# Half of the old tiles combined beside the last projections, attention turned by DMA transposes

### Which function is being tuned?

```python
xn = layernorm(x)                              # x: 32 x 2048 x 1024
q, k, v = split(einsum('bsh,oh->bso', xn, W_qkv))
attn = softmax(q k^T / sqrt(1024))
s = (attn v) W_out^T
f = xn + sum over the top 2 of 8 experts of cw_e * (relu(xn W1[e] + b1[e]) W2[e] + b2[e])
out = x + s * silu(f)
```

### What does the change do?

- Old tiles 0 to 3 are combined beside the projections of batch 2 and tiles 12 to 23 beside those of batch 3; the others (4 to 11, 24 to 31) in the loops, one for every two own tiles.
- Every buffer of the combining has two places (N of batch 2 and M are used up by then; batch 3's M and N are loaded into another region), gathers are issued up to two tiles ahead, except for the normalised x of own tiles, which has one.
- VectorE adds x in place of GpSimd.
- In batches 2 and 3 the attention weights are turned by one DMA transpose for each query tile (128x2048, issued by ACT, SBUF to SBUF) in place of 16 PE transposes and two ACT copies.
- The first token gathers of the experts are issued 16 weight casts earlier.

```diff
 # ACT
+            def turn_attn(b, qt):
+                n = b * QT + qt
...
+                    s.wait_ge(t_c, 2 * n)
+                s.wait_ge(a_ex, 4 * n + 4)
+                s.dma_start_transpose(attnT[:, :].rearrange("p (k q) -> p k q", k=QT),
+                                      attn_sb[:, :]).then_inc(d_at, 16)
+            def normal_old(o):
+                if o >= 2:
+                    s.wait_ge(v_of, 3 * (o - 2) + 1)
...
+                s.wait_ge(d_xo[o % 2], 16 * (o // 2 + 1))
+                s.activation(old_x[o % 2], xa[:, o % 2, :], AF.Identity, ...).then_inc(a_fo, 1)
+            def tanh_old(o):
+                s.wait_ge(v_os, 2 * o + 2)
+                s.activation(old_x[o % 2], old_yA[o % 2], AF.Tanh, scale=0.5).then_inc(a_to, 1)
             for b in (2, 3):
                 for n in range(32):
                     queries(b, n)
...
+                    if b == 3 and n % 5 == 3 and n < 30:
+                        tanh_old(12 + n // 5)
+                        normal_old(13 + n // 5)
                 exps(b, 0)
                 for n in range(32):
                     values(b, n)
...
+                    if b == 2 and n in (7, 13, 20):
+                        o = {7: 1, 13: 2, 20: 3}[n]
+                        tanh_old(o)
+                        normal_old(o + 1)
+                    if b == 3 and n % 5 == 3 and n < 30:
+                        tanh_old(18 + n // 5)
+                        normal_old(19 + n // 5)
...
-                evict_attn(b, 0)
+                turn_attn(b, 0)
                 for qt in range(QT):
                     i = (b - 2) * QT + qt
+                    o = old_beside(i)
+                    tanh_own(i)
+                    if i % 2 == 0:
+                        tanh_old(o)
                     if qt < QT - 1:
                         exps(b, qt + 1)
                     if i < 2 * QT - 1:
+                        normal_own(i + 1)
+                    if i % 2 == 1 and o < 2 * QT - 1:
+                        normal_old(o + 1)
                     if qt < QT - 1:
-                        evict_attn(b, qt + 1)
+                        turn_attn(b, qt + 1)
 # SP
+            def x_old(o):
...
+                    q.wait_ge(d_oo[o % 2], 16 * (o // 2))
+                q.dma_start(out=xa[:, o % 2, :], in_=x_d[...]).then_inc(d_xo[o % 2], 16)
+            def store_old(o):
+                q.wait_ge(v_of, 3 * o + 3)
+                q.dma_start(out=out_d[...], in_=xa[:, o % 2, :]).then_inc(d_oo[o % 2], 16)
...
+                    for o in OLD_P[3]:
+                        store_old(o)
+                        if o < 23:
+                            x_old(o + 2)
+                        load_s(o + 2)
 # VectorE
+            def old_sum(o):
+                f = old_yA[o % 2]
+                v.wait_ge(a_fo, o + 1)
+                v.wait_ge(d_yao[o % 2], 16 * (o // 2 + 1))
+                v.scalar_tensor_tensor(f, f, cwA[:, o:o + 1], old_x[o % 2], ALU.mult, ALU.add).then_inc(v_os, 1)
...
+                v.scalar_tensor_tensor(f, old_yB[o % 2], cwB[:, o:o + 1], f, ALU.mult, ALU.add).then_inc(v_os, 1)
+            def old_end(o):
+                f = old_yA[o % 2]
+                v.wait_ge(a_to, o + 1)
+                v.scalar_tensor_tensor(f, old_x[o % 2], 1.0, f, ALU.add, ALU.mult).then_inc(v_of, 1)
...
+                v.tensor_mul(f, f, s_sb[:, o % 2, :]).then_inc(v_of, 1)
...
+                v.tensor_add(xa[:, o % 2, :], xa[:, o % 2, :], f).then_inc(v_of, 1)
...
+                    old_sum(12)
+                    for o in range(12, 23):
+                        if o == 17:
+                            row_max(3, 0, (0, 1, 2, 3))
+                        old_sum(o + 1)
+                        old_end(o)
+                    old_end(23)
 # PE
-                attn_transposes(b, 0)
                 for qt in range(QT):
                     if qt < QT - 1:
                         scores(b, qt + 1)
                     context(b, qt, 0)
                     context(b, qt, 1)
-                    if qt < QT - 1:
-                        attn_transposes(b, qt + 1)
```

More of the change, by code:

```diff
@@ L96, in build_program @@
         wv_r, wo_r = blk(R[1][:, 0:8192]), blk(R[1][:, 8192:16384])
-        M_r = [blk(R[2][:, 0:8192])] * 2 + [blk(R[0][:, 0:8192])] * 2
-        N_r = [blk(R[2][:, 8192:16384])] * 2 + [blk(R[0][:, 8192:16384])] * 2
+        M_r = [blk(r[:, 0:8192]) for r in (R[2], R[2], R[0], R[1])]
+        N_r = [blk(r[:, 8192:16384]) for r in (R[2], R[2], R[0], R[1])]
         xf = [fm(R[4]), fm(R[3]), fm(R[1]), fm(R[3])]
@@ L123, in build_program, with old_beside @@
               for p in (xa[:, 2, :], xa[:, 3, :], oldf[:, :], xa[:, 0, :])]
+        mh = R[0][:, 0:8192].bitcast(F32).rearrange("p (n h) -> p n h", n=4)
         nh = R[0][:, 8192:16384].bitcast(F32).rearrange("p (n h) -> p n h", n=4)
-        ownf, own_yA, own_yB, old_yA = (nh[:, i, :] for i in range(4))
-        old_yA = [old_yA, xntm[:, :, :].rearrange("p n h -> p (n h)").bitcast(F32)]
-        old_yB = spare[:, :].bitcast(F32)
+        old_x = [oldf[:, :], mh[:, 0, :]]
+        old_yA = [xntm[:, :, :].rearrange("p n h -> p (n h)").bitcast(F32), mh[:, 1, :]]
+        old_yB = [spare[:, :].bitcast(F32), mh[:, 2, :]]
+        own_x, own_yA, own_yB = nh[:, 0, :], [mh[:, 3, :], nh[:, 1, :]], [nh[:, 2, :], nh[:, 3, :]]
+        OLD_P = {2: range(0, 4), 3: range(12, 24)}
+        def old_beside(i):
+            return (4 if i < QT else 24 - QT // 2) + i // 2
         top8 = oldf[:, 0:512].rearrange("p (t e) -> p t e", t=NT)
@@ L158, in build_program @@
         sems = lambda name, n: [sem(f"{name}{i}") for i in range(n)]
-        p_set, p_ao, p_aw = sem("p_set"), sem("p_ao"), sem("p_aw")
+        p_set = sem("p_set")
         d_wq, d_wk, d_wv, d_wo, d_gw = (sem(n) for n in ("d_wq", "d_wk", "d_wv", "d_wo", "d_gw"))
@@ L168, in build_program @@
         d_w1, d_w2, d_b1, d_b2 = sems("d_w1", 2), sems("d_w2", 2), sems("d_b1", 2), sems("d_b2", 2)
[L169 to L172, removed]
+        d_xt, d_at = sems("d_xt", 4), sem("d_at")
+        d_yao, d_ybo, d_yaw, d_ybw = (sems(n, 2) for n in ("d_yao", "d_ybo", "d_yaw", "d_ybw"))
+        d_xo, d_xw, d_oo, d_ow = (sems(n, 2) for n in ("d_xo", "d_xw", "d_oo", "d_ow"))
         t_mf, t_lt, t_g, t_q, t_v = (sem(n) for n in ("t_mf", "t_lt", "t_g", "t_q", "t_v"))
@@ L184, in build_program @@
         v_oh, v_id = sem("v_oh"), sem("v_id")
-        v_y, v_co, v_cw = sem("v_y"), sem("v_co"), sem("v_cw")
+        v_y, v_os, v_of, v_cw, v_ow = (sem(n) for n in ("v_y", "v_os", "v_of", "v_cw", "v_ow"))
         Y_STORES = [len(range(s, NST, 4)) for s in range(4)]
@@ L306, in pool @@
                 cast(i)
-                if i == 14 * NE - 1:
+                if i == 12 * NE - 1:
                     g.wait_ge(v_d, D_ALL)
@@ L335, in rows @@
                 gather(dst, y_d, pos_i[:, k, tile:tile + 1], s)
[L337 to L360, removed]
@@ new lines, in old_second, with old_first, own_second @@
+            def old_second(o):
+                if o >= 2:
+                    g.wait_ge(v_os, 2 * (o - 2) + 2)
+                rows(old_yB[o % 2], 1, o, d_ybo[o % 2])
+            def old_first(o):
+                if o >= 2:
+                    g.wait_ge(v_of, 3 * (o - 2) + 3)
+                rows(old_yA[o % 2], 0, o, d_yao[o % 2])
+            def own_second(i):
+                if i >= 2:
+                    g.wait_ge(v_cw, 5 * (i - 2) + 2)
+                rows(own_yB[i % 2], 1, 2 * QT + i, d_ybw[i % 2])
@@ new lines, in own_first @@
+            def own_first(i):
+                if i >= 2:
+                    g.wait_ge(v_ow, i - 1)
+                rows(own_yA[i % 2], 0, 2 * QT + i, d_yaw[i % 2])
+            old_first(0)
+            old_second(0)
+            old_second(2)
+            old_first(2)
+            g.wait_ge(t_q, 96)
+            old_first(1)
+            old_second(1)
+            for o in range(3, 6):
+                old_second(o)
+                old_first(o)
+            g.wait_ge(t_v, 96)
+            for i in range(2):
+                own_first(i)
+                own_second(i)
@@ new lines, in pool @@
+            for b in (2, 3):
+                if b == 3:
+                    for o in OLD_P[3]:
+                        old_second(o + 2)
+                        old_first(o + 2)
+                for i in range((b - 2) * QT, (b - 1) * QT):
+                    o = old_beside(i)
+                    if i + 2 < 2 * QT:
+                        own_second(i + 2)
+                    if o + 2 < 2 * QT:
+                        if i % 2 == 0:
+                            old_second(o + 2)
+                        else:
+                            old_first(o + 2)
+                    if i + 2 < 2 * QT:
+                        own_first(i + 2)
@@ L366, in load_x @@
                 sl = n % 4
[L367 to L378, removed]
+                if n >= 4:
+                    q.wait_ge(v_xn, n - 3)
+                b, i = n // QT, n % QT
```

(218 more changed lines are left out.)

### What did one profiled run look like?

The page is one execution under the profiler, slowest core; times in us unless marked ns, Lnnn a source line. Parts: engine busy times, 40 slices in busy tenths (PEclk is TensorE's granted clock), DMA queues, the critical chain, the costliest instruction groups (busy, mean ns, idle before and its releaser), DMA issues.

```text
span 3770.6 us, 58233 instructions; the slowest of 8 cores (3729.5 to 3770.6 us)
## 1 busy us (share of the span) xinstructions
PE 3538.0 (94%) x22210; PEld 2090.5 (55%) x22210; DVE 1132.7 (30%) x2038; ACT 1115.9 (30%) x2323; POOL 837.6 (22%) x766
## 2 busy tenths in 40 slices
PE   4999889998899999999989999999999998899887
PEld 2444444444566766666656766667666444344333
DVE  3546557432001011010001011010110048842887
ACT  1333223332122222222222222222222344443444
POOL 0000001111112121121221121121211036521555
PEclk9999999999999999999999999999999999999998
DMA  8889999999527427245293543727333447751776
GB/s 180 186 195 167 169 162 109 115 160 161 171 73 245 103 73 265 77 151 196 68 248 88 195 142 124 223 78 254 82 82 114 102 134 248 234 165 50 236 232 213
DMA packets 344911, 591.28 MB, mean 157 GB/s; under 512 B 224448, under 2 KB 224704, under 8 KB 340032
## 3 DMA queue, kind: packets, MB, share of 16 engines
q0 software_dynamic: 94560, 322.74, 37.5%
q1 hardware_dynamic: 229632, 190.36, 19.3%
q10 hardware_dynamic: 20448, 74.46, 5.1%
HBM read 970.55 MB, written 204.47 MB: 312 GB/s over the span
## 4 chain that ended last, share of the span: by engine, by line
PE 74%; DMA 11%; DVE 7%; POOL 3%; issue 3%; ACT 1%; another core or an unknown queue 1%; SPq 0%; DVEq 0%; POOLq 0%; ACTq 0%
PE pb L629 26%; PE pb L646 25%; PE pb L545 6%; PE pb L578 5%; PE pb L565 5%; DMA r<-y_scr,pos_i 5%; DMA xa<-x 4%; PE pb L615 4%; POOL xa L354 3%; DVE r L1064 2%; DVE asc L925 2%; PE pb L491 1%; DMA xa<-xa 1%; DMA r<-w2s,widx 1%; PE pb L600 1%
## 5 line engine op out<-in xcount | busy, mean ns | idle before, releaser
L646 PE MATMUL pb<-r 128*128 128x512 bf16 x4544 | 994.4, 380 | 11.3 <-DMA r<-w2s,widx 11.3
L847 ACT ACTIVATE r<-pb,b1g 128x256 bf16<-128x256 f32 x1136 | 478.3, 473 | 1529.6 <-PE pb L629 1529.6
L629 PE MATMUL pb<-xa,r 128*128 128x256 bf16 x6784 | 754.0, 274 | 23.0 <-DMA xa<-xa 12.0
L646 PEld LDWEIGHTS pb<-r 128*128 128x128 bf16 x4544 | 445.0, 98 | 534.1 <-issue 14.4
L629 PEld LDWEIGHTS pb<-xa,r 128*128 128x128 bf16 x6784 | 666.0, 98 | 114.1 <-issue 23.9
L578 PE MATMUL pb<-r 128*128 128x512 bf16 x2048 | 478.2, 394 | 2.2 <-ACT r L763 2.2
L615 PE MATMUL pb<-r,attnT 128*128 128x512 bf16 x2048 | 459.1, 381 | 3.7 <-ACT attnT L786 3.7
L260 POOL DMA_INDIRECT r<-w2s,widx x71 | 71.2, 1003 | 1474.5 <-ACT r L847 1426.2
L1058 DVE TENSOR_TENSOR r<-pb,attn 128x512 f32<-128x512 f32 x144 | 99.6, 692 | 928.5 <-PE pb L646 928.5
L1058 DVE TENSOR_TENSOR r<-pb,attnT 128x512 f32<-128x512 f32 x140 | 96.9, 692 | 889.4 <-PE pb L646 889.4
L578 PEld LDWEIGHTS pb<-r 128*128 128x128 bf16 x2048 | 205.2, 102 | 249.0 <-issue 37.4
(11 more groups left out here) (145 smaller groups left out, 2335.5 us busy)
## 6 DMA issues: line engine op xcount, KB each, us to landing
y_scr<-r ACTq DMA_DIRECT2D x142, 512.0 KB, 3.8
xa<-x SPq DMA_DIRECT2D x128, 512.0 KB, 7.6
w1s<-w POOLq DMA_DIRECT2D x64, 512.0 KB, 12.0
w2s<-w POOLq DMA_DIRECT2D x64, 512.0 KB, 9.5
out<-xa SPq DMA_DIRECT2D x64, 512.0 KB, 3.7
s_scr<-s_sb SPq DMA_DIRECT2D x32, 256.0 KB, 8.2
s_sb<-s_scr SPq DMA_DIRECT2D x32, 256.0 KB, 3.7
xn_scr<-xntm SPq DMA_DIRECT2D x31, 256.0 KB, 14.3
```

What stands on the lines that cost most here:

```text
L629: o = t.matmul(pb[hd % 4 // 2][:, (hd % 2) * UT:(hd % 2 + 1) * UT], W1[j % 2][:, hc * DH + hd * 128:hc * DH + (hd + 1) * 128], xT[j % 4][: ...
L646: o = t.matmul(pb[4 + 2 * ti + half][:, :], hbuf[:, hd, ti * 128:(ti + 1) * 128], W2[j % 2][:, hd * H + half * 512:hd * H + (half + 1) * 512],
L847: s.activation(hbuf[:, hd, :], pb[hd % 4 // 2][:, (hd % 2) * UT:(hd % 2 + 1) * UT], AF.Relu, bias=b1g[:, j % 2, hd:hd + 1]).then_inc(a_h, 1)
```

### How long did it take before?

| | us |
|---|---|
| time, median of 3 runs (lowest to highest) | 3771.64 (3763.74 to 3796.69) |
| profiled execution: its own time | 3772.18 |
| its span, slowest core (all cores) | 3770.6 (3729.5 to 3770.6) |
| PE busy | 3538.0 (94%) |
| DVE, ACT, POOL busy | 1132.7, 1115.9, 837.6 |

### What was expected?

The prediction took the query-tile loops of batches 2 and 3 and the projections ahead of them to decide: about 85 us saved against 120 lost, which it summed to about 27 us slower, 3798 us, range 3740 to 3850.

### Faster or slower?

Slower: a run takes 4.4% more time than it did.

The changed kernel takes 1.0441 times the kernel before (95% interval 1.0376 to 1.0505). Its four runs took 3918.91 to 4239.08 us (median 4044.8; before: median 3767.69). The profiled execution took 3918.91 us.

A forecast was written before the change was run, and what follows sets the result against it.

The forecast's parts named there:

- 85 us saved in the two loops over query tiles: Loops of batches 2 and 3: a step falls from about 18 to 15.6 us, about 85 us saved over 32 steps.
- 120 us lost in the projections: Projections of batches 2 and 3: ten intervals lose nearly 100 us, the seam some 10, batch 2's fewer tiles another 10.
- serial cycle: Beside batch 3's projections: each old tile takes about 18.3 us from normalise to load, while ACT gives it 8.7 us.
- the transpose's landing time: Loops of batches 2 and 3: the 128x2048 DMA transpose lands in 6 to 9 us, behind 7 us of scores.

### Why was the prediction half right, and too low by over 100 us?

The direction was right, the size was not: a kernel about 27 us slower was forecast (3798 us, at most 3850), and it became 4.4% slower, with 3919 us in the profiled execution. The forecast added two terms, 85 us saved in the two loops over query tiles and 120 us lost in the projections ahead of them. Their sum is 35 us, not 27; the other 8 stand without a term.

**The main cause of the measured outcome.** The loops got nothing from the change, because PE waits 138.9 us for the DMA transposes, and the projections lost 130 us to the old tiles (tiles of batches 0 and 1, combined only now) beside them. With the PE transposes put back and nothing else altered, the kernel took 1.0044 times the time before instead of 1.0441, and with VectorE ending each old tile before it sums the next as well, 0.9791.

**Projections: right.** The forecast was that each old tile beside them passes a serial cycle (normalise, two sums, three steps of the end, store, load) of 18.3 us, while ACT, which also evicts the products, gives it only 8.7, at a loss of 120 us. The trace shows 18.0 us a round and a loss of 130. With no old tile combined there the two stages took 120 and 128 us, against 121 each before; with the end put ahead of the next sum they took 84 us less than as changed. The two places of each buffer did not overlap, because VectorE's program order tied one place to the other. How much that tie cost was still underestimated when it was cut: 45 us were expected back, 84 came.

**Loops: the step that failed.** It was the transpose's landing time: "one of twice the size beside busy queues should take 6 to 9" us, about what the 7 us of scores hide, so that a step takes 15.6 us and the loops save 85. Instead the two loops took 18 us more than before. The transpose landed in 4.6 us in a quiet step, but in 10 to 30 in most of the steps where an old tile's transfers were in the queues, mostly near 20 in the first loop, and PE waited 138.9 us for it. The estimate scaled a latency, 3.4 us for half the size, by the size and a little for the load; it did not ask how much of the DMA engines' time the transposes need. That can be estimated from the stretches, share times length: with PE transposes the DMA engines are busy for 0.64 x 236.0 = 151 and 0.56 x 238.7 = 134 us in the two loops, about 9 us a step; with DMA transposes for 0.76 x 328.4 = 250 and 0.70 x 285.1 = 200 us. By this estimate each of the 16 transposes of a loop adds 4 to 6 us of all 16 DMA engines, for 0.52 MB. A step of 14 us would have 13 to 15 us of DMA work in it on average, and more in every second step, where an old tile's transfers come: there the engines were busy for nearly all of 20 us.

**Which part of it must go.** Taking away either suffices. Without the old tiles in the loops, the DMA transpose hid and the loops took 234 and 227 us. With all old tiles but PE transposes they took 236 and 239, at 14.8 us a step. Holding the old tile's transfers back until a transpose had landed did not help (loops 369 and 296 us): they met the next transpose. Against the kernel before, the rest of the change (half of the old tiles elsewhere, two places, VectorE adding x) is thus worth about 121 us in the loops (596 to 475), more than the 85 forecast for all of it.

**What stays open.** In which order a DMA engine serves the transpose's packets among the others was not tried; the traces show only that it lands about when the burst has drained. Nor is it known what makes up the 46 us that the projections still lose with each tile ended first.

### What carries over to other kernels?

A transpose moved from a busy PE to the DMA engines is paid in their time and in latency: before moving it, add its engine time to what the queues already carry in one step, and look at the fullest step, not the mean share. Two places overlap only if no engine's program order ties the one to the other; where a tile is finished behind the start of the next, a double buffer is a single one. An engine that evicts for PE should not carry, in the same queue, work that waits for a store and a load.

### What did the runs show of the hardware?

- A 128x2048 transpose is 2080 packets of about 250 bytes (0.52 MB), where the other traffic of the 20 us beside it is about 1,180 packets for 4.1 MB. Its packets took 46.6% of all 16 DMA engines' time in the 6.3 us of the quiet step (2.9 us) and 26.8% in the 20 us of the full one (5.4 us). The Trainium skill, "DMA: Bandwidth & Descriptors", section "Queues, rings and completion order", says that each DMA engine takes turns between its queues by whole packets. That would fit a transfer of many small packets coming late, if the packets that the profile counts are those that the skill means; no run here isolates it.
- Its issue held ACT's queue for 1.3 to 2 us in quiet steps, for 2.9 to 5.6 us in steps with an old tile's transfers, and once for 12.19 us; ACT's other work waited behind it.
- The clock followed PE's waits: it was granted at 0.86 and 0.90 on average in the loops with DMA transposes, 1.00 and 0.99 with PE transposes. Right after a wait of 13.50 us a context product of 32 matmuls took 9.37 us (from 3124.23 us) instead of 7.07; after the other long waits of the first loop it mostly took 1.6 to 2.3 us longer too, on top of the wait.
- VectorE's second sum of an old tile (L1064, `cwB`) took 3405 and 3937 ns on average in the kernel before (one row for each of its two places), single ones 1.28 to 4.14 us. One of 4.11 us from 3112.14 us covers an add of GpSimd (L360, 2.36 us from 3112.79), while one of 1.28 us from 3296.02 ended before GpSimd's add of its step began (3298.14). After the change, with those adds on VectorE, it took 1285 ns (L1191). Part of the 121 us may come from there; no run separates it.
